# Attention's PSUM banks split three and three, the scan's w products in states 8 to 14, and loops written out

## The chip, the cores and the metric

The kernel runs on one core of one Trainium2 chip, as one program for a whole two-layer network in fp32 (TensorE partly reads its operands as fp32r, a form of fp32 that it multiplies faster). The metric is the time of one execution on the device, in microseconds (us). The core's engines have queues of their own and meet by semaphores: TensorE (PE; PEld is its weight load), VectorE (DVE), ScalarE (ACT), GpSimd (POOL) and SyncE (SP), which issues most DMAs here. PSUM, the memory that TensorE writes to, has eight banks.

## The reference, cut to what matters

```python
x = layernorm(x + attention(x, Wq, Wk, Wv, Wo))          # x: (4, 1024, 512), 16 heads of 32, rotary, causal
x = layernorm(x + ffn(x, w1, w2, w3))                    # weights quantised to -1, 0, 1; hidden 1408
x = layernorm(x + mamba(x, ...))                         # 1024 channels, 16 states each
x = layernorm(x + moe(x, router_w, w1, v1, w2))          # 64 experts, top 8

# the selective scan inside mamba, for every token t, channel d, state n:
dA = exp(dt_t[:, :, None] * A[None])
h  = h * dA + (dt_t * u_t)[:, :, None] * B_t[:, None, :]
y  = einsum('bdn,bn->bd', h, C_t)
y  = (y + u * D) * silu(z)                               # the gate

# attention: softmax(mask(q k^T / sqrt(32))) v, then Wo
```

## The kernel before

The phases follow each other behind barriers: attention (L57 on), FFN (L577), front (L866: projections and convolution of the Mamba layer), scan (L1295), route (L1598), experts, final. Each phase writes out the program of each engine; all order is that of the engines' queues as the code emits them.

**Attention** goes over four batches (`turn`), three in a device-side loop (`Fori`) and the last one written out. A turn has four groups of four heads. For each group PE computes transposed scores in 12 rounds (`attend`, L408: a round is one pair of a block of 512 queries and a tile of 128 keys). In a round it makes the next round's four scores, one per head (`scores`, L427), each into its own PSUM bank sc_T; ACT takes the exp (L340); PE multiplies the probabilities with V into o_acc and with ones into l_acc (`values`, L437). The softmax's maxima come from a first pass for the group ahead: 48 pieces (`piece`, L396 and L399) in two banks called misc, which DVE reduces (L517), spread over rounds 3 to 9 (`PIECES_IN`, `some`). After round 10 PE transposes the column of maxima (`turn_max`, L405), ACT negates it (`negate_max`, L323), and SP sends it into the stacked queries (`send_max`). The two misc banks are used in turn, too, by the projections of Q, K and V (L376, L384) and the output projection of the batch (stage D, L480), whose result DVE adds to x (L548) and normalises. A score waits for the exp that last read its bank; a use of misc waits for whoever read the use two before.

**The scan** has 16 units (four batches, two halves of time, two halves of the channels) of 16 states. A state n of a unit has, on POOL, an input `sc_hb = sc_w * B_n` (L1417); on ACT four decays (L1451); on DVE four scans along time (L1556); then PE turns the result (L1489), ACT weighs it by C (L1441), and PE adds it up in y_acc (L1495). There are four slots of sc_hb, so POOL runs some states ahead. sc_w = dt * xs for the next unit is made by POOL in four products (`weigh`, L1407) between the inputs of this unit; the first of them waits until dt, xs and sz of the next unit are loaded. Those tiles have two buffers each. DVE gates a finished unit in state 2 of the unit behind it (L1539: sz = y_acc * sz, after each of that state's four scans); SP then stores the gated sz, waits for the store, and issues the loads of the unit after next into the buffers that came free:

```python
# POOL, after the input of state n (L1420)
c, rest = divmod(n - WEIGH_AT, WEIGH_EVERY)
if rest == 0 and 0 <= c < GROUP: weigh(<the next unit>, c)
# SP, for unit i (L1378 on)
sp.wait_ge(gated, (unit_no(b, i) + 2) * GROUP)
...
sp.dma_start(piece(yg_d, b, i), sz[:, i % 2]).then_inc(stored[i % 2], 16)
...
sp.wait_ge(stored[i % 2], ...); load(b + (i + 2) // UNITS, (i + 2) % UNITS)
```

FFN, front, route and experts have device-side loops over chunks, batches or pairs of experts, with a first or last pass written out.

Of the kernel before, what the change touches and what calls it, by code (L numbers as in the profile page):

```python
# [13 lines left out]
P = 128  # L14
# [42 lines left out]
def attention_phase(nc, x, xT, wqT, wkT, wvT, woT, cos, sin, x1):  # L57
# [21 lines left out]
    HIGH_STEP = 2  # L79
    assert sum(PIECES_IN) == len(PIECES) and len(PIECES_IN) == ROUNDS  # L80
# [33 lines left out]
    assert n_uses % 2 == 0  # L114

# [6 lines left out]

    def emptied(b, u):

        return b * (n_uses // 2) + (u - LEAD + 1) // 2 + 2

    assert LEAD % 2 == 1

    with ExitStack() as ctx:
# [22 lines left out]
        misc = [ps(f"misc{i}", [P, BANK]) for i in range(2)]  # L152
        sc_T = [ps(f"sc_T{h}", [P, BANK]) for h in range(HG)]
# [5 lines left out]
        misc_free = [sem(f"misc_free{i}") for i in range(2)]  # L159
# [23 lines left out]
        def _(sp):  # L183
# [11 lines left out]
            def send_max(b, j, v):  # L195

                sp.wait_ge(misc_free[v % 2], emptied(b, v))
# [33 lines left out]
            with sp.Fori(0, B - 1) as b:  # L231
                turn(b, False)
            turn(B - 1, True)
# [4 lines left out]
        def _(pool):  # L238
# [48 lines left out]
            with pool.Fori(0, B - 1) as b:  # L287
                turn(b, False)
            turn(B - 1, True)

        @block.scalar
        def _(act):
            act.sem_inc(misc_free[0], 2)
            act.sem_inc(misc_free[1], 1)
# [3 lines left out]
            def take(b, j, half, u):  # L298
# [4 lines left out]
                for qk in range(2):  # L303
                    act.wait_ge(misc_full, filled(b, u + qk))
                    act.activation(raw[:, qk, half * BANK:(half + 1) * BANK], misc[(u + qk) % 2][:],
                                   ACT.Copy).then_inc(misc_free[(u + qk) % 2], 1)

            def take_values(b, u, tiles=range(QT)):
                for t in tiles:
                    act.wait_ge(misc_full, filled(b, u + t))  # L310
                    act.activation(v_all[:, t, :], misc[(u + t) % 2][:], ACT.Copy).then_inc(misc_free[(u + t) % 2], 1)
# [6 lines left out]
            def negate_max(b, j, v):  # L318
# [4 lines left out]
                act.activation(max_row[:], misc[v % 2][0:HG * QT, 0:P], ACT.Copy, scale=-1.0).then_inc(misc_free[v % 2], 1)  # L323

            def turn(b, last):
                for stage, i, u in schedule(last)[0]:
# [4 lines left out]
                    if stage == "C":  # L331
                        g, more = i // QB, not (last and i // QB == GROUPS - 1)
                        for s, (qb, kt) in enumerate(STEPS[i % QB]):
# [4 lines left out]
                            for h in range(HG):  # L338
                                act.wait_ge(sc_full, r * HG + h + 1)
                                act.activation(probs[:, round_of(i, s) % 2, h, q0:], sc_T[h][:, q0:], ACT.Exp, scale=SCALE)\  # L340
# [3 lines left out]
                            if more and round_of(i, s) % ROUNDS == ROW_ROUND:  # L344
# [16 lines left out]
            with act.Fori(0, B - 1) as b:  # L361
                turn(b, False)
            turn(B - 1, True)

        @block.tensor
        def _(pe):
# [4 lines left out]
            def project(b, j, half, u):  # L371

                for qk in range(2):
                    pe.wait_ge(misc_free[(u + qk) % 2], emptied(b, u + qk - 2))
                    for k in range(KD):
                        last = pe.matmul(misc[(u + qk) % 2][:], (w_q, w_k)[qk][:, k, (j % GROUPS) * P:(j % GROUPS + 1) * P],  # L376
# [3 lines left out]
            def values_of(b, u):  # L380
                for t in range(QT):
                    pe.wait_ge(misc_free[(u + t) % 2], emptied(b, u + t - 2))
                    for k in range(KD):
                        last = pe.matmul(misc[(u + t) % 2][:], x_T[:, k, t * P:(t + 1) * P], w_v[:, k, :], start=k == 0, stop=k == KD - 1)  # L384
                    last.then_inc(misc_full, 1)

            def piece(b, j, n, v):

                h, qt, k0, nk = PIECES[n]
                bank = misc[v % 2]  # L390
# [4 lines left out]
                pe.wait_ge(misc_free[v % 2], emptied(b, v - 2))  # L395
# [6 lines left out]
            def turn_max(b, j, v):  # L402
                pe.wait_ge(max_done, b * GROUPS + j + 1)
                pe.wait_ge(misc_free[v % 2], emptied(b, v - 2))
                pe.transpose(misc[v % 2][0:HG * QT, 0:P], max_col[:].rearrange("p h t -> p (h t)"), ident[:])\  # L405
                  .then_inc(misc_full, 1)

            def attend(b, i, u, more):  # L408
# [5 lines left out]
                if i == 0:  # L414

                    for v in (-2, -1):
                        pe.wait_ge(misc_free[v % 2], emptied(b, v))

                def scores(s, heads):
                    qb, kt = steps[s]  # L420
                    r = b * TURN_ROUNDS + round_of(i, s)
                    q0 = max(0, kt * P - qb * BANK)
                    diagonal = kt * P >= qb * BANK
                    for h in heads:

                        pe.wait_ge(exp_done, r * HG + h + 1)
                        last = pe.matmul(sc_T[h][:, q0:], k_st[:, g % 2, h, kt * P:(kt + 1) * P],  # L427
                                         q_st[:, g % 2, h, qb * BANK + q0:(qb + 1) * BANK], start=True, stop=not diagonal)
                        if diagonal:
                            last = pe.matmul(sc_T[h][:, q0:q0 + P], ident_b[:], mask_T[:], start=False, stop=True)  # L430
# [11 lines left out]
                for s in range(len(steps)):  # L442
# [21 lines left out]
            def turn(b, last):  # L464
                for stage, i, u in schedule(last)[0]:
# [9 lines left out]
                    if stage == "D":  # L475
                        pe.wait_ge(block_done, b * BLOCKS + BLOCKS + 1)
                        for t in range(QT):
                            pe.wait_ge(misc_free[(u + t) % 2], emptied(b, u + t - 2))
                            for k in range(GROUPS):
                                done = pe.matmul(misc[(u + t) % 2][:], out_T[:, k, t * P:(t + 1) * P], w_o[:, k, :],  # L480
# [13 lines left out]
            with pe.Fori(0, B - 1) as b:  # L494
                turn(b, False)
            turn(B - 1, True)

        @block.vector
        def _(dve):
            dve.sem_inc(block_done, 1)  # L500
            def exchange(b, j, u):
# [5 lines left out]
                for qk in range(2):  # L507

                    dve.wait_ge(misc_free[(u + qk) % 2], emptied(b, u + qk))
# [3 lines left out]
            def piece_max(b, n, v):  # L513
# [3 lines left out]
                dve.tensor_reduce(dst, misc[v % 2][:, 0:nk], AX, ALU.max).then_inc(misc_free[v % 2], 1)  # L517

            def join_max(b, v):

                for w in (v - 1, v):
                    dve.wait_ge(misc_free[w % 2], emptied(b, w))
# [3 lines left out]
            def turn(b, last):  # L526
                for stage, i, u in schedule(last)[0]:
# [15 lines left out]
                    if stage == "D":  # L543
                        for t in range(QT):
# [3 lines left out]
                            dve.tensor_tensor(r, misc[(u + t) % 2][:], r, ALU.add).then_inc(misc_free[(u + t) % 2], 1)  # L548
                            dve.wait_ge(misc_free[(u + t) % 2], emptied(b, u + t))
# [14 lines left out]
            with dve.Fori(0, B - 1) as b:  # L564
# [1784 lines left out]
```

## Time and profile before

| | us |
|---|---|
| three runs | 4990.62, 5001.35, 5009.61 (median 5001.35) |
| the profiled execution | 5005.33 |
| its span, first to last instruction | 5003.8 |
| attention (0 to 1376) | 1376 |
| FFN (to 1980) | 604 |
| front (to 2683) | 703 |
| scan (to 4276) | 1593 |
| route, experts, final | 298, 341, 89 |

The bounds of the stages are read from the timeline and rounded. Over the whole span PE is busy 80%, DVE 57%, ACT 45%, POOL 41%, and TensorE's mean granted clock is 0.905 of full speed. These are averages over stages with different limits; the rows below go stage by stage.

### The profile page before, as it was taken

Reading aid. Unit: us, or ns where it says so; the run is one execution under the profiler, and the core shown is the slowest. Engines: PE = TensorE matmul, PEld = TensorE weight load, DVE = VectorE, ACT = ScalarE, POOL = GpSimd, SP = SyncE. Lnnn points to the kernel's source line nnn. Section 1 sums busy time; section 2 is a strip of 40 time slices with the busy share of each in tenths; the row PEclk is TensorE's granted clock in tenths of the full one; section 3 lists DMA queues with packets and bytes.
Section 4 is the critical chain, followed back from the end, with each engine's and each line's share of the span. In section 5 each row is a group of like instructions: output and inputs, shape, how many; then the busy total and the mean of one; then the engine's idle time right before and its main releaser. Section 6 shows DMA issues by size and latency. Waiting matters only on the chain. (4 is left out here: it accounts for less than half of the span.)

```text
span 5003.8 us, 62615 instructions
## 1 busy us (share of the span) xinstructions
PE 3999.9 (80%) x21463; PEld 2609.4 (52%) x21463; DVE 2873.5 (57%) x4125; ACT 2269.1 (45%) x4056; POOL 2060.3 (41%) x1028
## 2 busy tenths in 40 slices
PE   8999999999869997999964776777677769794661
PEld 3444444444357775655643655665566547583220
DVE  2553554535442223477877877887688869485115
ACT  1332323323232222254454876887688869331120
POOL 4331323303012221022226867886788769430231
PEclk8999999999989998999986988999899989896786
DMA  3111221211120002122214112022110110465997
GB/s 110 58 41 56 69 85 43 52 59 52 44 93 18 34 34 85 70 98 96 93 70 144 51 66 87 35 68 76 60 68 35 68 68 10 154 234 175 283 306 240
DMA packets 186765, 448.35 MB, mean 90 GB/s; under 512 B 18208, under 2 KB 19872, under 8 KB 185984
## 3 DMA queue, kind: packets, MB, share of 16 engines
q1 hardware_dynamic: 164016, 376.33, 22.3%
q0 software_dynamic: 18256, 60.19, 4.2%
q10 hardware_dynamic: 4224, 8.39, 0.4%
q8 instruction: 151, 2.47, 0.2%
q14 instruction: 118, 0.97, 0.1%
HBM read 266.31 MB, written 127.94 MB: 79 GB/s over the span
## 5 line engine op out<-in xcount | busy, mean ns | idle before, releaser
L1417 POOL TENSOR_TENSOR sc_hb<-sc_w,sc_b_all 128x2048 f32<-128x2048 f32 x256 | 1154.6, 4546 | 18.2 <-DMA sc_b_all<-bc_d 15.7
L1489 PE MATMUL sc_turn<-sc_ident,sc_hb 128*128 128x128 f32 x4096 | 671.1, 288 | 417.5 <-ACT sc_h_T L1441 202.6
L1451 ACT ACTIVATE sc_decay<-sc_dt,sc_a_neg 128x512 f32<-128x512 f32 x1024 | 802.6, 784 | 338.3 <-DVE sc_hb L1556 334.0
L1441 ACT ACTIVATE sc_h_T<-sc_turn,sc_c_col 128x512 f32<-128x512 f32 x1024 | 793.6, 775 | 20.2 <-PE sc_turn L1489 17.7
L1489 PEld LDWEIGHTS sc_turn<-sc_ident,sc_hb 128*128 128x128 f32 x4096 | 453.0, 144 | 640.9 <-ACT sc_h_T L1441 365.1
L1556 DVE TENSOR_TENSOR_SCAN sc_hb<-sc_decay,sc_hb 128x512 f32<-128x512 f32 x512 | 604.9, 1216 | 174.3 <-POOL sc_hb L1417 159.2
L1556 DVE TENSOR_TENSOR_SCAN sc_hb<-sc_decay,sc_state,sc_hb 128x512 f32<-128x512 f32 x512 | 613.9, 1265 | 154.0 <-POOL sc_hb L1417 146.5
L1495 PE MATMUL sc_y_acc<-sc_ident,sc_h_T 128*128 128x128 f32 x4096 | 617.5, 279 | 0.0
L1495 PEld LDWEIGHTS sc_y_acc<-sc_ident,sc_h_T 128*128 128x128 f32 x4096 | 496.7, 145 | 0.1
L340 ACT ACTIVATE at_probs<-at_sc_T 128x512 f32<-128x512 f32 (+3 forms) x768 | 319.0, 503 | 272.9 <-PE at_sc_T L430 223.1
L517 DVE TENSOR_REDUCE at_part_max<-at_misc 128x1 f32<-128x512 f32 (+3 forms) x512 | 287.8, 587 | 107.8 <-PE at_misc L399 52.1
L517 DVE TENSOR_REDUCE at_max_col<-at_misc 128x1 f32<-128x128 f32 (+3 forms) x256 | 120.2, 487 | 358.4 <-PE at_misc L399 357.7
L396 PE MATMUL at_misc<-at_k_st,at_q_st 96*128 96x512 f32 (+3 forms) x768 | 298.9, 431 | 15.7 <-DVE at_part_max L517 7.0
L667 POOL TENSOR_TENSOR ff_hl<-ff_hid,ff_hh 128x512 fp32r<-128x512 f32 x88 | 113.5, 1290 | 474.5 <-ACT ff_hh L700 474.5
L263 POOL TENSOR_TENSOR at_raw<-at_raw,at_cos 128x1024 f32<-128x1024 f32 x32 | 75.9, 2373 | 548.5 <-DVE at_high L511 548.5
L823 DVE TENSOR_TENSOR ff_hid<-ff_up,ff_gate 128x512 f32<-128x512 f32 x88 | 60.8, 691 | 389.6 <-ACT ff_gate L695 389.6
L427 PE MATMUL at_sc_T<-at_q_st,at_k_st 97*128 97x512 f32 (+3 forms) x768 | 263.8, 416 | 10.5 <-DMA at_q_st<-at_max_row 5.6
L1010 POOL TENSOR_SCALAR fr_series<-fr_soft 128x512 f32<-128x512 f32 x56 | 55.1, 984 | 519.2 <-ACT fr_soft L1076 326.8
L396 PEld LDWEIGHTS at_misc<-at_k_st,at_q_st 96*128 96x128 f32 x768 | 149.7, 197 | 204.9 <-DVE at_part_max L517 93.3
L1143 PE MATMUL fr_ring<-fr_xh,fr_wh 128*128 128x512 f32 x512 | 218.9, 427 | 29.1 <-ACTq L1097 23.2
L1407 POOL TENSOR_TENSOR sc_w<-sc_dt,sc_xs 128x512 f32<-128x512 f32 x60 | 76.6, 1277 | 341.5 <-DMA sc_sz<-sz_d 341.5
L1143 PE MATMUL fr_ring<-fr_xl,fr_wh 128*128 128x512 f32 x512 | 207.5, 405 | 0.0
(258 smaller groups left out, 7078.2 us busy)
## 6 DMA issues: line engine op xcount, KB each, us to landing
ex_w<-in_w SPq DMA_DIRECT2D x32, 1536.0 KB, 9.8
sc_b_all<-bc_d SPq DMA_DIRECT2D x32, 1024.0 KB, 12.2
ex_w<-in_w SPq DMA_DIRECT2D x32, 768.0 KB, 14.9
at_q_st<-at_high SPq DMA_DIRECT2D x128, 128.0 KB, 3.4
sz_d<-fr_sz SPq DMA_DIRECT2D x64, 256.0 KB, 2.0
xs_d<-fr_xs SPq DMA_DIRECT2D x64, 256.0 KB, 2.0
dt_d<-fr_soft SPq DMA_DIRECT2D x64, 256.0 KB, 2.1
sc_dt<-dt_d SPq DMA_DIRECT2D x16, 1024.0 KB, 5.1
```

The source lines that it names most:

```text
L340: act.activation(probs[:, round_of(i, s) % 2, h, q0:], sc_T[h][:, q0:], ACT.Exp, scale=SCALE)\
L396: last = pe.matmul(bank[:, 0:nk], q_st[0:STACK, j % 2, h, qt * P:(qt + 1) * P], k_st[0:STACK, j % 2, h, k0:k0 + nk], start=True, stop=not ...
L427: last = pe.matmul(sc_T[h][:, q0:], k_st[:, g % 2, h, kt * P:(kt + 1) * P], q_st[:, g % 2, h, qb * BANK + q0:(qb + 1) * BANK], start=True, ...
L517: dve.tensor_reduce(dst, misc[v % 2][:, 0:nk], AX, ALU.max).then_inc(misc_free[v % 2], 1)
L667: pool.tensor_tensor(hl[:, slot(j, m)], hid[:, slot(j, m)], hh[:, slot(j, m)].bitcast(F32), ALU.subtract).then_inc(hl_done, 1)
L1143: last = pe.matmul(ring[u % RING][:], w[:, k, col:col + P], part[:, k], start=k == 0 and w is wh and part is xh, stop=k == KD - 1 and w is wl)
L1417: pool.tensor_tensor(hb[:, n % STATE_SLOTS], w[:, i % 2], b_all[:, i // 2, n].unsqueeze(1).broadcast_to([P, GROUP, CHUNK]), ALU.mult)\
L1441: act.activation(h_T[:, (n * BLOCKS + k) % TURN_SLOTS], turn_b[k % 2][:], ACT.Copy, scale=c_col[:, i // 2, k, n:n + 1]).then_inc(h_T_done, 1)
L1451: act.activation(decay[c % 2][:], dt[:, i % 2, c], ACT.Exp, scale=a_neg[:, i % 2 * GROUP + c, n:n + 1]).then_inc(decay_done, 1)
L1489: last = pe.transpose(turn_b[k % 2][:, c], hb[:, n % STATE_SLOTS, c, k * P:(k + 1) * P], ident[:])
L1495: last = pe.matmul(y_acc[c][:, k * P:(k + 1) * P], h_T[:, (n * BLOCKS + k) % TURN_SLOTS, c], ident[:], start=False, stop=n == N_ST - 1 and ...
L1556: dve.tensor_tensor_scan(hb[:, n % STATE_SLOTS, c], decay[c % 2][:], hb[:, n % STATE_SLOTS, c], state[:, i % 2 * GROUP + c, n:n + 1] if i ...
```

## The change

- Attention: misc gets three banks and the transposed scores three; both rotate, a score by its running number. So a score waits for the exp three scores before it (it was four), and a use of misc for the reader three uses before (it was two). The quarters of a round's pieces move: scores 0 and 1, quarter 0, score 2, quarter 1, score 3, values into o_acc, quarter 2, values into l_acc, quarter 3. ACT's `negate_max` comes after the exps of round 11 and not of round 10. DVE's join of the maxima waits for all three banks.
- Scan: `weigh` is emitted behind the inputs of states 8, 10, 12 and 14, not 2, 6, 10 and 14.
- The loops of the computing engines in attention, FFN, front, route and experts, and SP's in attention, become Python loops, so that every pass is written out. SP's other loops stay.

The core of the diff:

```diff
+    MISC, SC = 3, 3
...
+    def bank_of(b, u):
+        return (b * n_uses + u - LEAD) % MISC
     def emptied(b, u):
-        return b * (n_uses // 2) + (u - LEAD + 1) // 2 + 2
+        return (b * n_uses + u - LEAD) // MISC + 2
+    def score_of(b, ci, step, h):
+        return (b * TURN_ROUNDS + round_of(ci, step)) * HG + h
...
-        misc = [ps(f"misc{i}", [P, BANK]) for i in range(2)]
-        sc_T = [ps(f"sc_T{h}", [P, BANK]) for h in range(HG)]
+        misc = [ps(f"misc{i}", [P, BANK]) for i in range(MISC)]
+        sc_T = [ps(f"sc_T{i}", [P, BANK]) for i in range(SC)]
...
-                            if more and round_of(i, s) % ROUNDS == ROW_ROUND:
+                            if more and round_of(i, s) % ROUNDS == ROW_ROUND + 1:
                                 negate_max(b, g + 1, u + sum(PIECES_IN[round_of(i, 0) % ROUNDS:]))
...
-                        pe.wait_ge(exp_done, r * HG + h + 1)
+                        pe.wait_ge(exp_done, score_of(b, i, s, h) + 1 - SC + HG)
...
-                    for q, heads in enumerate((range(HG // 2), range(HG // 2, HG))):
+                    for q, heads in enumerate(((0, 1), (2,), (3,))):
                         if s + 1 < len(steps):
                             scores(s + 1, heads)
-                        some(q)
+                        if q < 2:
+                            some(q)
...
-                for w in (v - 1, v):
+                for w in range(v - MISC + 1, v + 1):
...
-            with dve.Fori(0, B - 1) as b:
-                turn(b, False)
-            turn(B - 1, True)
+            for b in range(B):
+                turn(b, b == B - 1)
...
-            with pool.Fori(0, CHUNKS // 2) as pair:
+            for pair in range(0, CHUNKS // 2):
...
-GATE_AT, WEIGH_AT, WEIGH_EVERY = 2, 2, 4
+GATE_AT, WEIGH_AT, WEIGH_EVERY = 2, 8, 2
```

## Rows read from the trace of the kernel before

**Rows 1.** By stretch: length; busy us (instructions) of PE, PEld, DVE, ACT, POOL; PEclk; DMA.

```profile
117.60:446.60 329.00, 313.08 (x1670) 146.95 (x1669) 161.21 (x268) 106.33 (x238) 90.91 (x64) 0.98 0.21 59
...
1104.20:1376.00 271.80, 240.07 (x1445) 112.46 (x1443) 130.89 (x211) 93.04 (x216) 46.10 (x36) 0.93 0.15 44
...
2683.00:4276.00 1593.00, 1169.28 (x8320) 936.30 (x8320) 1255.77 (x1220) 1232.26 (x2052) 1226.04 (x316) 0.89 0.18 62
```

**Rows 2.** Waits: engine, line; waited for; us in total, times, longest.

```profile
POOL sc_w L1407 <- DMA sc_sz<-sz_d: 341.5, 15, 25.2
ACT sc_decay L1451 <- DVE sc_hb L1556: 334.0, 67, 23.5
DVE sc_hb L1556 <- POOL sc_hb L1417: 305.8, 16, 23.0
```

**Rows 3.** Timeline: start us, us, engine, line, operation, [idle before <-releaser]; POOL.

```profile
3109.35 1.26 POOL L1407 TENSOR_TENSOR sc_w<-sc_dt,sc_xs 128x512 f32<-128x512 f32 x1 [23.38 <-DMA sc_sz<-sz_d]
```

**Rows 4.** Timeline of DVE in the same unit of the scan.

```profile
3088.51 0.68 DVE L1539 TENSOR_TENSOR sc_sz<-sc_y_acc,sc_sz 128x512 f32<-128x512 f32 x1
...
3115.09 1.22 DVE L1556 TENSOR_TENSOR_SCAN sc_hb<-sc_decay,sc_hb 128x512 f32<-128x512 f32 x1 [20.77 <-POOL sc_hb L1417]
```

**Rows 5.** One line's instructions, the gate: ns min/median/max, first and last start.

```profile
L1539 DVE TENSOR_TENSOR sc_sz<-sc_y_acc,sc_sz x64: 659/663/692, 2785.0 to 4272.3; 128x512 f32<-128x512 f32 x64
```

**Rows 6.** Timeline of DVE in the last unit of the scan.

```profile
4197.28 0.67 DVE L1539 TENSOR_TENSOR sc_sz<-sc_y_acc,sc_sz 128x512 f32<-128x512 f32 x1
4197.86 1.27 DVE L1556 TENSOR_TENSOR_SCAN sc_hb<-sc_decay,sc_state,sc_hb 128x512 f32<-128x512 f32 x1
...
4203.18 27.12 DVE L1556 TENSOR_TENSOR_SCAN sc_hb<-sc_decay,sc_state,sc_hb 128x512 f32<-128x512 f32 x23
```

**Rows 7.** Timeline of POOL in the last units of the scan.

```profile
4157.52 18.07 POOL L1417 TENSOR_TENSOR sc_hb<-sc_w,sc_b_all 128x2048 f32<-128x2048 f32 x4
...
4213.99 9.05 POOL L1417 TENSOR_TENSOR sc_hb<-sc_w,sc_b_all 128x2048 f32<-128x2048 f32 x2 [0.24 <-PE sc_turn L1489]
...
4227.95 4.54 POOL L1417 TENSOR_TENSOR sc_hb<-sc_w,sc_b_all 128x2048 f32<-128x2048 f32 x1 [0.21 <-PE sc_turn L1489]
4232.70 4.54 POOL L1417 TENSOR_TENSOR sc_hb<-sc_w,sc_b_all 128x2048 f32<-128x2048 f32 x1 [0.21 <-PE sc_turn L1489]
```

**Rows 8.** Table by stretch, the scan's first unit.

```profile
2690.70:2774.30 83.60, 68.06 (x469) 54.98 (x470) 75.29 (x79) 72.88 (x122) 77.90 (x21) 0.88 0.30 102
```

**Rows 9.** Table by stretch, FFN's last iteration of the loop and the pass behind it.

```profile
1687.20:1823.80 136.60, 130.42 (x561) 104.62 (x561) 34.57 (x64) 36.47 (x59) 28.38 (x22) 0.98 0.09 31
1823.80:1960.40 136.60, 128.84 (x545) 102.97 (x546) 33.36 (x62) 36.43 (x57) 28.36 (x22) 0.98 0.07 24
```

**Rows 10.** Costliest groups: count; busy us, mean ns; idle before, what ended most.

```profile
L396 PE MATMUL at_misc<-at_k_st,at_q_st 96*128 96x512 f32 (+3 forms) x768 | 298.9, 431 | 15.7 <-DVE at_part_max L517 7.0
```

**Rows 11.** Waits of attention's four turns alone.

```profile
PEld at_misc L396 <- DVE at_part_max L517: 85.3, 153, 0.8
...
PEld at_sc_T L427 <- ACT at_probs L340: 38.2, 81, 1.4
...
PEld at_sc_T L427 <- DMA at_q_st<-at_max_row: 6.1, 2, 3.3
```

**Rows 12.** Timeline of ACT at two places of attention's second turn.

```profile
479.36 1.06 ACT L316 ACTIVATE at_high<-at_raw 128x1024 fp32r<-128x1024 f32 x1 [3.57 <-POOL at_raw L267]
...
503.38 0.27 ACT L323 ACTIVATE at_max_row<-at_misc 32x128 fp32r<-32x128 f32 x1 [5.14 <-PE at_misc L405]
```

**Rows 13.** Timeline of PE at two places of attention's second turn.

```profile
504.39 0.43 PE L437 MATMUL at_o_acc<-at_probs,at_v_all 128*32 128x128 f32 x8 [1.13 <-ACT at_probs L340]
...
717.52 5.49 PE L480 MATMUL at_misc<-at_w_o,at_out_T 128*128 128x512 f32 x6 [3.43 <-DVE at_x_tok L548]
```

**Rows 14.** Table by stretch, attention's lead-in and the projection of its second turn.

```profile
72.10:107.60 35.50, 28.64 (x81) 16.62 (x79) 24.99 (x48) 2.71 (x3) 22.00 (x16) 0.59 0.38 89
...
704.00:718.00 14.00, 10.39 (x17) 4.52 (x18) 1.24 (x3) 0.00 (x0) 0.46 (x1) 0.74 0.85 223
```

More of the change, by code:

```diff
@@ L286, in _ @@
                 stack_part(pool, j, PARTS - 1, stacked_p)
-            with pool.Fori(0, B - 1) as b:
-                turn(b, False)
-            turn(B - 1, True)
+            for b in range(B):
+                turn(b, b == B - 1)
         @block.scalar
         def _(act):
-            act.sem_inc(misc_free[0], 2)
-            act.sem_inc(misc_free[1], 1)
+            for free in misc_free:
+                act.sem_inc(free, 1)
             act.sem_inc(exp_done, HG)
@@ L360, in _ @@
             negate_max(0, 0, -1)
-            with act.Fori(0, B - 1) as b:
-                turn(b, False)
-            turn(B - 1, True)
+            for b in range(B):
+                turn(b, b == B - 1)
         @block.tensor
@@ L381, in values_of @@
                 for t in range(QT):
-                    pe.wait_ge(misc_free[(u + t) % 2], emptied(b, u + t - 2))
+                    pe.wait_ge(misc_free[bank_of(b, u + t)], emptied(b, u + t - MISC))
                     for k in range(KD):
-                        last = pe.matmul(misc[(u + t) % 2][:], x_T[:, k, t * P:(t + 1) * P], w_v[:, k, :], start=k == 0, stop=k == KD - 1)
+                        last = pe.matmul(misc[bank_of(b, u + t)][:], x_T[:, k, t * P:(t + 1) * P], w_v[:, k, :], start=k == 0, stop=k == KD - 1)
                     last.then_inc(misc_full, 1)
@@ L493, in _ @@
             turn_max(0, 0, -1)
-            with pe.Fori(0, B - 1) as b:
-                turn(b, False)
-            turn(B - 1, True)
+            for b in range(B):
+                turn(b, b == B - 1)
         @block.vector
@@ L563, in _ @@
             join_max(0, -2)
-            with dve.Fori(0, B - 1) as b:
-                turn(b, False)
-            turn(B - 1, True)
+            for b in range(B):
+                turn(b, b == B - 1)
 HID = 1408
@@ L710, in _ @@
             magnitudes(2)
-            with act.Fori(0, CHUNKS // 2 - 1) as pair:
+            for pair in range(0, CHUNKS // 2 - 1):
                 turn(pair)
@@ L778, in _ @@
             pe.wait_ge(quantized, 4)
-            with pe.Fori(0, CHUNKS // 2 - 1) as pair:
+            for pair in range(0, CHUNKS // 2 - 1):
                 turn(pair)
@@ L851, in _ @@
             quantize(2)
-            with dve.Fori(0, CHUNKS // 2 - 1) as pair:
+            for pair in range(0, CHUNKS // 2 - 1):
                 turn(pair)
@@ L1018, in turn @@
                         begin(chunk_no(b, h) * KC + t, t % 2, t, e_t)
-            with pool.Fori(0, B - 1) as b:
+            for b in range(0, B - 1):
                 turn(b)
@@ L1122, in _ @@
             turn(0, first=True)
-            with act.Fori(1, B) as b:
+            for b in range(1, B):
                 turn(b)
@@ L1193, in _ @@
             turn(0, first=True)
-            with pe.Fori(1, B) as b:
+            for b in range(1, B):
                 turn(b)
@@ L1268, in _ @@
             turn(0, first=True)
-            with dve.Fori(1, B) as b:
+            for b in range(1, B):
                 turn(b)
@@ L1732, in split @@
                     pool.dma_start(second[b], zeros[:]).then_inc(zeroed, 16)
-            with pool.Fori(0, B - 1) as b:
+            for b in range(0, B - 1):
                 for h in range(HALVES):
@@ L1797, in _ @@
             turn(0, first=True)
-            with act.Fori(1, B - 1) as b:
+            for b in range(1, B - 1):
                 turn(b)
@@ L1872, in _ @@
             turn(0, first=True)
-            with pe.Fori(1, B) as b:
+            for b in range(1, B):
                 turn(b)
@@ L1963, in _ @@
             turn(0, first=True)
-            with dve.Fori(1, B) as b:
+            for b in range(1, B):
                 turn(b)
@@ L2039, in _ @@
             act.wait_ge(const_made, 4)
-            with act.Fori(0, PAIRS // TURN) as q:
+            for q in range(0, PAIRS // TURN):
                 for s in range(TURN):
@@ L2099, in _ @@
             turn(0, first=True)
-            with pool.Fori(1, PAIRS // TURN - 1) as q:
+            for q in range(1, PAIRS // TURN - 1):
                 turn(q)
@@ L2111, in _ @@
             pe.transpose(row_b[:], sel[:].rearrange("e g c -> e (g c)"), ident[0:EXPERTS, 0:EXPERTS]).then_inc(rows_turned, 1)
-            with pe.Fori(0, PAIRS // TURN) as q:
+            for q in range(0, PAIRS // TURN):
                 def turn(s):
@@ L2215, in _ @@
             turn(0, True)
-            with dve.Fori(1, PAIRS // TURN) as q:
+            for q in range(1, PAIRS // TURN):
                 turn(q)
```

52 lines of the change are left out of this document (24 added, 28 removed).

## The prediction, made before the change was run

> **What bounds the kernel now.** I read the table by stage first [rows 1]. The order of the stages is fixed, so each must be judged by its own limit. In attention TensorE (PE) is busy 313.1 of the 329.0 us of a turn, at a granted clock of 0.98: PE-bound, with 15.9 us idle in a turn to be won at most. In the scan no engine is full: of 1593 us ACT, VectorE (DVE) and POOL are each busy some 1226 to 1256, and the clock is 0.89. Three engines that stop together ask for a common cause, so the waits come next [rows 2]. POOL's product sc_w (`weigh`, L1407) waits 341.5 us for the load of sc_sz, in 15 waits of up to 25.2 us; DVE's scans wait 305.8 us for POOL's sc_hb; ACT's decays wait 334.0 us for DVE. The three sums are one stall, handed on. The timeline shows it: POOL idles 23.4 us before `weigh` at 3109.35 [rows 3], DVE runs dry and idles 20.8 us until 3115.09 [rows 4].
>
> Why is the load late? DVE's first gate (L1539) of this unit starts at 3088.51 [rows 4]; the gates make SP store the gated tile and then refill that buffer. POOL asks for the refill straight behind state 2 and gets it 20.8 us after the gate (3109.35 − 3088.51). Other units differ little: the longest wait exceeds this one by 1.8 us [rows 2, 3].
>
> **Scan.** The change puts the four `weigh` calls behind states 8, 10, 12 and 14 rather than 2, 6, 10 and 14. Nothing is added or removed; POOL's queue holds the same 16 inputs and 4 products a unit. Only what stands behind the wait moves: inputs 3 to 8 no longer queue behind the load.
>
> The unit without the stall is seen in the trace: the last one has nothing to weigh. There POOL's inputs follow each other at 4.75 us, 4227.95 to 4232.70 [rows 7], waiting 0.21 us each for the others, so POOL isn't the limit. A gate adds 0.58 us to DVE and ACT behind it (4197.28 to 4197.86 on DVE, where the next scan starts; I take it from the spacing of the gates [rows 6]). A unit without stall thus takes 16 × 4.75 + 4 × 0.58 = 78.3 us. POOL's own work with `weigh` is below that: four inputs take 18.07 us [rows 7] and a product 1.26 [rows 3], 19.3 together or 77.3 a unit.
>
> A unit now: first gates at 2785.0 [rows 5] and 4197.28 [rows 6] are 14 units apart, 1412.3 / 14 = 100.9 us. Saved: 14 × (100.9 − 78.3) = 316 us. The first unit takes 83.6 us [rows 8] with no gates in it; 16 × 4.75 = 76.0, and I take 6 of the 7.6 us, since its start has a ramp. The last has nothing to lose. **Scan: −322 us.**
>
> Does the load arrive in time? In the last unit POOL ends the input of state 8 at 4213.99 + 9.05 = 4223.0 [rows 7], 25.8 us after the first gate at 4197.28 [rows 6]. The load needs 20.8, at the longest 22.6 us: a margin of 3 to 5. Each us past it first eats POOL's lead. That lead: 23 scans from 4203.18 take 27.12 us [rows 6], the first of them the unit's 13th, so state 8 begins 20 scans later, at 4226.8, 3.8 us behind its input. The closer spacing costs lead: a pair of inputs with a product takes 2 × 4.52 + 1.26 = 10.3 us against 9.5 for the others, so four pairs lose 3.2 and leave 0.6. Tight, but the ten states behind win it back at 0.21 us each plus the four gates. Should 0.6 not hold, POOL pays some 0.7 us a unit, 10 in all. Ends of the scan: −338 (all 7.6 us, and a unit by POOL's 77.3) to −300.
>
> **Loops written out.** The same instructions in the same order; what goes is the branch. FFN's iterations, one in the loop and the last one, which is written out already, take 136.6 us each [rows 9]. The Trainium skill (Runtime: NRT & Kernel Launch, "Instruction fetch mechanics") says that a taken branch whose target isn't at hand makes the engine fetch before it goes on, and so favours unrolling; by it the sum would fall a little further. The two rows, equal to 0.1 us, show no such gain. **0**; ±5 for whatever the longer code fetches is my guess.
>
> **Attention.** Five things move. Each stands beside PE, which is the bound.
> - ACT's `negate_max` (L323) waits 5.14 us for PE's transpose with four finished scores queued behind it [rows 12]; PE then waits 1.13 us for those exps [rows 13]. Behind them, it costs PE nothing: 15 × 1.13 = 17. The row of maxima leaves later by about as much, which the groups with no projection in between feel (two waits of the scores for that DMA now, 6.1 us [rows 11]): 2 back. −15.
> - The output projection: PE stands 3.43 us until DVE has emptied a bank at the end of each batch [rows 13], because DVE waits for x. A third bank lets the third tile run; three turns count, the last one's tail is DVE's. −10.
> - Maximum pieces: the weight loads of L396 wait 85.3 us for part_max [rows 11], mostly under the matmul before. 153 × 0.431 [rows 10] is 66, so some 19 us could be felt; the sister waits on max_col are alike and fewer. Ends 0 and −28. In the rounds before exp(7) the gain is swallowed: ACT waits 3.57 us for POOL's rotation there [rows 12] and the scores behind it stand. I take −13, and +5 for that place, where three score banks let PE run one score less ahead.
> - Lead-in: 48 pieces between 72.1 and 107.6 with PE busy 28.6 of 35.5 us and DVE 25.0 [rows 14]. Between 0 and −10.5 (DVE full); I take −6.
> - Three score banks: the fourth score of a round waits for the exp of the first. Now a score's load waits 38.2 us in 81 waits, 0.47 each [rows 11]. In the rounds with no or few pieces between (6 of 12, 16 groups: 96) nothing covers it. 0 to 0.47 each; with the exps as short as they are in the small rounds I take 0.2: +19.
>
> **Attention: −15 − 10 − 13 + 5 − 6 + 19 = −20**, ends −58 and +25.
>
> **Sum.** 5005.3 (profiled) − 322 − 20 = 4663; the profiled run is 4 us above the median of the three, so 4659.
>
> **Rivals.**
> 1. The load is late after all. For: 3 us of margin. Against: POOL's clock starts with the same gate. If it lands 4 us later, 14 × (4 − 3) + 10 for lost lead costs 24: 4683.
> 2. Attention loses: three score banks cost all of 0.47 a round and the pieces give nothing, +25: 4704. Against: PE has pieces to run in half of the rounds.
> 3. The change doesn't do what it says: another engine turns out to wait for the same load, or the four products in one cluster stall DVE as long as now. About 5000. Against: nobody but `weigh` and the next unit reads these tiles, and the next unit is 47 us off (78 − 31).
> 4. **Slower: PE's clock in attention.** The one stretch where PE cycles through few banks with a wait behind each, the lead-in, had a granted clock of 0.59 [rows 14], near the lower level of 1.2 GHz, against 0.98 in the turns [rows 1], and the projection behind its 3.4 us pause 0.74 [rows 14]. Were the shorter cycle of three score banks to bring the turns to that 0.74, a turn's 313.1 us become 313.1 × 0.98 / 0.74 = 415, +102 in three turns and, from 240 at 0.93, +62 in the last: +368, 5047. It decides below about 0.76. Against: the turns hold 0.98 through 81 such waits. The Trainium skill (TensorE: Matmul & The Clock Gate, "A second HAM failure mode: psum-queue depth-cycling") tells of this: cycling through PSUM banks left PE idle briefly between groups, and the clock went back and forth. The rows of the turns don't show it yet.
>
> **Chances.** Forecast 0.72 (4620 to 4680); rival 1, 0.08; rival 2, 0.08; better than 4620 0.04; rival 3, 0.03; rival 4, 0.04; 0.01 elsewhere, slower. A measurement tells about 0.5%, 25 us. Faster 0.92, same 0.03, slower 0.05. With the ends of the terms the range is 4618 to 4704, which leaves 0.12 out.
>
> **What would show it.** In the scan: no wait of `weigh` on sc_sz beyond some us, first gates about 78 us apart, the stage near 1270 us, its clock back near 0.98. If `weigh` still waits, rival 1; if DVE waits for POOL in short pieces, the lead was too small. In attention: a turn near 324 us; no wait of o_acc for the exps of the last round; more waits of scores on ACT; no 3.4 us in the projection. FFN's 136.6 us unchanged. A clock of the turns below 0.9 would be rival 4.

## The result, and the profile after

The changed kernel takes 4673.1 us (median of four runs, 4668.9 to 4679.5) against 5003.2 before (4990.6 to 5009.6): a ratio of 0.934, 95% interval 0.932 to 0.937. Timed once more beside an experiment below, it gave 4672.0 (4665.2 to 4683.0), ratio 0.933 (0.932 to 0.935). 4659 was forecast, in a range of 4618 to 4704.

The forecast comes out by its largest term, and misses in the next. The table by stretch of the changed kernel, in the order of [rows 1] (attention's four turns, then the scan; each stretch begins with the same instruction as before):

```profile
109.20:440.80 331.60, 317.15 (x1671) 147.43 (x1669) 158.72 (x268) 107.50 (x237) 90.85 (x64) 0.97 0.21 58
440.80:768.20 327.40, 312.40 (x1671) 145.42 (x1669) 158.57 (x268) 108.78 (x238) 90.92 (x64) 0.98 0.21 59
768.20:1098.90 330.70, 315.71 (x1671) 146.53 (x1669) 158.72 (x268) 108.77 (x238) 90.87 (x64) 0.97 0.21 58
1098.90:1370.70 271.80, 242.27 (x1445) 112.60 (x1443) 129.06 (x211) 96.23 (x216) 45.72 (x35) 0.93 0.15 40
2680.20:3948.10 1267.90, 1144.27 (x8320) 907.49 (x8320) 1246.01 (x1219) 1225.45 (x2051) 1228.07 (x316) 0.99 0.23 77
```

The scan's stage fell from 1593 to 1268 us, by 325, with nearly the same busy times as in [rows 1] and a clock of 0.99 instead of 0.89. Attention's first turn begins 8.4 us earlier than in [rows 1] (the lead-in), but the three whole turns take 989.7 us where they took 986.6, and the last one 270.8 where it took 266.4 (its row above runs on into FFN, as that of [rows 1] does). So attention ends 0.9 us earlier than before, at 1369.7 and not at 1370.6 us. Its end is here, and in all that follows, the point 0.7 us before the first instruction of FFN. Of the 20 us forecast there nothing is left in this profile, and 9 us in that of the kernel's second timing.

In the scan, the changed kernel has no wait of `weigh` (L1407) at all. In this order: one line's instructions (the gate), the timeline of DVE at two gates, that of POOL, and the waits:

```profile
L1539 DVE TENSOR_TENSOR sc_sz<-sc_y_acc,sc_sz x64: 665/669/692, 2776.5 to 3944.5; 128x512 f32<-128x512 f32 x64
```

```profile
3090.56 0.67 DVE L1539 TENSOR_TENSOR sc_sz<-sc_y_acc,sc_sz 128x512 f32<-128x512 f32 x1
...
3869.42 0.67 DVE L1539 TENSOR_TENSOR sc_sz<-sc_y_acc,sc_sz 128x512 f32<-128x512 f32 x1
```

```profile
3105.36 9.06 POOL L1417 TENSOR_TENSOR sc_hb<-sc_w,sc_b_all 128x2048 f32<-128x2048 f32 x2 [0.24 <-PE sc_turn L1489]
3114.37 1.28 POOL L1407 TENSOR_TENSOR sc_w<-sc_dt,sc_xs 128x512 f32<-128x512 f32 x1
```

```profile
ACT sc_decay L1451 <- DVE sc_hb L1556: 33.7, 66, 8.6
...
DVE sc_hb L1556 <- POOL sc_hb L1417: 6.2, 1, 6.2
```

First gates are (3869.42 − 2776.5) / 14 = 78.1 us apart, where [rows 5, 6] gave 100.9 and the forecast 78.3. The gate at 3090.56 is its unit's second; the first, 1.7 us before it, lies 25.5 us ahead of the product at 3114.37, and 25.8 was forecast. DVE's waits for POOL, 305.8 us in [rows 2], are 6.2, one wait at the phase's start.

In attention the waits have changed places. Waits of the turns of the changed kernel, beside [rows 11]:

```profile
PEld at_sc_T L428 <- ACT at_probs L343: 67.7, 148, 1.8
...
PE at_sc_T L428 <- ACT at_probs L343: 28.9, 43, 1.6
...
PEld at_misc L398 <- DVE at_part_max L518: 8.3, 30, 0.3
```

The pieces' weight loads waited 85.3 us for part_max; now 8.3. The scores' waits for the exps went up, from 38.2 us to 67.7. A third bank was taken from one wait and given to the other. But that alone doesn't explain the loss; the timeline of the first group does. ACT's in one fence, PE's in the next, then the table by stretch:

```profile
143.23 1.06 ACT L319 ACTIVATE at_high<-at_raw 128x1024 fp32r<-128x1024 f32 x1 [3.59 <-POOL at_raw L271]
144.19 2.04 ACT L343 ACTIVATE at_probs<-at_sc_T 128x512 f32<-128x512 f32 x4
```

```profile
144.82 0.51 PE L428 MATMUL at_sc_T<-at_q_st,at_k_st 97*128 97x512 f32 x1 [1.44 <-ACT at_probs L343]
```

```profile
143.00:144.00 1.00, 0.38 (x3) 0.06 (x1) 1.00 (x3) 0.77 (x1) 1.00 (x2) 1.00 0.00 0
144.00:145.00 1.00, 0.18 (x1) 0.18 (x1) 0.30 (x1) 1.00 (x3) 1.00 (x1) 1.00 0.00 0
145.00:146.00 1.00, 1.00 (x9) 0.16 (x9) 0.00 (x0) 1.00 (x3) 1.00 (x2) 1.00 0.00 0
146.00:147.00 1.00, 1.00 (x7) 0.50 (x3) 0.00 (x0) 0.23 (x1) 1.00 (x1) 0.57 0.00 0
147.00:157.00 10.00, 10.00 (x37) 4.07 (x36) 4.39 (x8) 2.39 (x4) 0.83 (x1) 0.50 0.01 2
```

This is the place of 479.36 us in [rows 12], one turn earlier: ACT's `split` of the rotated rows (it copies their upper part, as fp32r, to at_high) waits 3.6 us for POOL, with the exps of four finished scores behind it. Before, PE had a fourth score bank and went on; its wait there was 0.20 us, for DVE:

```profile
479.23 0.50 PE L396 MATMUL at_misc<-at_k_st,at_q_st 96*128 96x512 f32 x1 [0.20 <-DVE at_part_max L517]
```

Now the fourth score needs the bank of the first, so PE stands 1.44 us, in the other groups 1.04 to 1.08; and soon after it resumes, the granted clock falls here to 0.50, the level of 1.2 GHz, for some 13 us.

### The profile page after: what moved, and what is told of

It reads as the page before. It is cut to its first block and busy times, and to the rows that moved or that the text cites. A ratio compares the mean times of both kernels' runs of the same rounds, so it can differ in the third digit from the quotient of the medians.

```text
span 4677.8 us, 57925 instructions
## 1 busy us (share of the span) xinstructions
PE 3975.8 (85%) x21463; PEld 2576.9 (55%) x21463; DVE 2854.9 (61%) x4125; ACT 2252.7 (48%) x4040; POOL 2062.2 (44%) x1028
## 5 line engine op out<-in xcount | busy, mean ns | idle before, releaser
L1451 ACT ACTIVATE sc_decay<-sc_dt,sc_a_neg 128x512 f32<-128x512 f32 x1024 | 826.3, 807 | 38.0 <-DVE sc_hb L1556 33.7
L1441 ACT ACTIVATE sc_h_T<-sc_turn,sc_c_col 128x512 f32<-128x512 f32 x1024 | 816.6, 798 | 2.6 <-PE sc_turn L1489 2.0
L1489 PE MATMUL sc_turn<-sc_ident,sc_hb 128*128 128x128 f32 x4096 | 660.0, 284 | 119.0 <-ACT sc_h_T L1441 54.9
L1489 PEld LDWEIGHTS sc_turn<-sc_ident,sc_hb 128*128 128x128 f32 x4096 | 442.0, 141 | 346.8 <-ACT sc_h_T L1441 220.1
L1495 PE MATMUL sc_y_acc<-sc_ident,sc_h_T 128*128 128x128 f32 x4096 | 598.6, 273 | 0.0
L1495 PEld LDWEIGHTS sc_y_acc<-sc_ident,sc_h_T 128*128 128x128 f32 x4096 | 478.4, 141 | 0.1
L518 DVE TENSOR_REDUCE at_part_max<-at_misc 128x1 f32<-128x512 f32 (+3 forms) x512 | 277.4, 585 | 129.0 <-PE at_misc L401 80.0
L428 PE MATMUL at_sc_T<-at_q_st,at_k_st 97*128 97x512 f32 (+3 forms) x768 | 292.7, 426 | 40.1 <-ACT at_probs L343 28.9
L398 PE MATMUL at_misc<-at_k_st,at_q_st 96*128 96x512 f32 (+3 forms) x768 | 293.6, 436 | 1.8 <-DVE at_max_col L518 1.3
L398 PEld LDWEIGHTS at_misc<-at_k_st,at_q_st 96*128 96x128 f32 x768 | 153.0, 203 | 179.9 <-issue 161.8
L428 PEld LDWEIGHTS at_sc_T<-at_q_st,at_k_st 97*128 97x128 f32 x768 | 151.0, 198 | 121.9 <-ACT at_probs L343 67.7
```

The lines of the kernel that those rows point to most:

```text
L398: last = pe.matmul(bank[:, 0:nk], q_st[0:STACK, j % 2, h, qt * P:(qt + 1) * P], k_st[0:STACK, j % 2, h, k0:k0 + nk], start=True, stop=not ...
L428: last = pe.matmul(sc_T[score_of(b, i, s, h) % SC][:, q0:], k_st[:, g % 2, h, kt * P:(kt + 1) * P], q_st[:, g % 2, h, qb * BANK + q0:(qb + ...
L518: dve.tensor_reduce(dst, misc[bank_of(b, v)][:, 0:nk], AX, ALU.max).then_inc(misc_free[bank_of(b, v)], 1)
L1441: act.activation(h_T[:, (n * BLOCKS + k) % TURN_SLOTS], turn_b[k % 2][:], ACT.Copy, scale=c_col[:, i // 2, k, n:n + 1]).then_inc(h_T_done, 1)
L1451: act.activation(decay[c % 2][:], dt[:, i % 2, c], ACT.Exp, scale=a_neg[:, i % 2 * GROUP + c, n:n + 1]).then_inc(decay_done, 1)
L1489: last = pe.transpose(turn_b[k % 2][:, c], hb[:, n % STATE_SLOTS, c, k * P:(k + 1) * P], ident[:])
```

## The experiments

The attention runs are compared round by round. The table is worked out from the traces: from the first matmul of `values` in a round to that in the next, summed over the 15 groups that have a group behind them, as the difference to the kernel before, in us. "Lead" is the shift of the very first one. Round 11 holds the projections behind it, and the output projection at a batch's end. Where the code is the same, a round agrees within 0.1 us in the sum, but for round 10 of e2_loops (0.14 us less in each group of the three turns that were a loop); rounds 0, 2, 3 and 11, where DMAs are waited for, vary by some us, and so do rounds in which the clock falls.

```
                     lead     0     1     2     3     4     5     6     7     8     9    10    11
changed              -8.0   3.7   4.0  -1.7   5.0  -6.8   7.2   7.9  -2.0  -1.0   3.2 -17.6   2.4
changed, second run  -9.4   5.6   4.0  -1.6   5.0  -6.8   7.2   0.6  -4.0  -1.0   3.2 -17.6   2.5
e2_loops              1.7  -0.2   0.0  -1.4   0.0  -0.1   0.0   0.0   0.0   0.0   0.0  -1.6   2.1
e3_negate             2.4  -2.6   0.0  10.2   9.3   2.7   2.6   0.0   0.0   0.0   0.0 -17.6   7.9
e8_split_later      -10.0   2.4   4.0  -1.6   5.0  -6.9 -12.0  -2.1  -4.0  -1.0   3.2 -17.6   2.7
e13_misc_2            0.6   5.1   4.0  -1.7   5.0   4.2   3.6   1.9   4.5   2.5   4.0 -17.6  12.7
e14_before_split      0.5   0.3   0.0   0.1   0.0   2.6   0.0   0.0   0.1   0.0   0.0   0.0   1.7
e15_banks_2_4        -1.1   2.3   0.0   2.9   1.6   2.6   0.0   0.1   0.0   0.0   0.0 -17.6   8.1
e16_old_order        -9.9   4.0   4.0  -1.6   6.9   2.9 -13.8  -1.4  -3.9  -3.0   3.2 -17.6   2.5
```

Times of single runs scatter by some 10 us; much of it comes from the experts' stage, which took 344.8 to 358.9 us in the ten traces with its loop written out, and 338.6 to 350.3 in the four with the loop. So stages are compared, not totals.

**The scan's edit alone** (kernel before, one line):

```diff
-GATE_AT, WEIGH_AT, WEIGH_EVERY = 2, 2, 4
+GATE_AT, WEIGH_AT, WEIGH_EVERY = 2, 8, 2
```

> The kernel before with the scan's edit alone (w products behind states 8 to 14). Theory: it carries nearly the whole gain. In the changed kernel first gates are 78.0 us apart against 100.9 before, 14 units, and the first unit loses its stall of 5.7 us: 14 x 22.9 + 5 = about 325 us off, a time near 4678, with attention's turns at the 329 us of before and no wait of the products on the load. Rival: part of the gain in the scan needs another edit (the written-out loops ahead of it); then first gates stay above 79 us apart and the time above 4690.

Measured: 4668.3 us, beside 5011.6 for the kernel before on the same chip; attention ends at 1370.4 us, `weigh` has no wait on the load, and first gates are 78.1 us apart, (3871.23 − 2778.3) / 14. One line carries the whole gain; the rest of the change, as it stands, gives nothing in the total that can be told from nought.

**The loops alone** (kernel before, all loops as in the diff above, nothing else).

> The kernel before with the loops written out and nothing else. Theory: nothing, a time within 10 us of before; the turns of attention 329 us, FFN and front within 4 us of before, experts within 6. Rival (a taken branch costs a fetch that the engine stands for): attention, FFN, front, route and experts fall together by over 10 us.

Measured: 4999.4 us beside 5011.6. By stage, in the trace: attention ends 0.8 us earlier, FFN takes 600.6 us instead of 603.4, front and route are within 0.5, experts 346.7 instead of 350.3. No fall of 10 us. The Trainium skill (Runtime: NRT & Kernel Launch, "Instruction fetch mechanics") says that a taken branch can make the engine fetch first; here that is worth less than the scatter.

**When must POOL ask?** Products behind states 4, 6, 8, 10 (changed kernel, `WEIGH_AT` 4):

> The changed kernel with the w products behind states 4, 6, 8 and 10 instead of 8, 10, 12 and 14. Theory: what counts is when POOL asks for the load, against when it lands. POOL ends the input of state 4 about 17.4 us into a unit (25.8 us after the first gate for state 8, less four states of 4.75, plus the 10.6 us from the unit's start to its first gate), the load lands 31.4 us in, so POOL waits 14 us, of which its lead covers 3.8: a unit gets some 10 us longer, first gates 88 us apart and not 78.0, the time some 145 us above the changed kernel's. Rival: the load isn't what the products waited for in the old place, but the cluster of products is what helps; then first gates stay at 78 us.

Measured: 4872.9 us, 200 above the changed kernel; first gates (4067.22 − 2772.5) / 14 = 92.5 us apart, where 88 were expected. The wait itself was as expected (the waits, this kernel):

```profile
POOL sc_w L1407 <- DMA sc_sz<-sz_d: 218.3, 14, 16.2
```

15.6 us a unit. What was wrong is the cover: POOL's lead of 3.8 us takes nothing off. A unit is POOL's own 77.3 us plus its wait, 92.9, within 0.4 us of what was measured. The same sum gives the kernel before: 77.3 + 24 (the waits of [rows 2] less the short first one, over 14) = 101.3, measured 100.9. The likely reason, not shown by itself, is that a lead must be won back in each unit, and POOL has but 0.7 us a unit to do it.

**A tighter cluster** (changed kernel, products behind states 10 to 13):

```diff
-GATE_AT, WEIGH_AT, WEIGH_EVERY = 2, 8, 2
+GATE_AT, WEIGH_AT, WEIGH_EVERY = 2, 10, 1
```

> The changed kernel with the w products behind states 10, 11, 12 and 13, one behind each input. Theory: POOL's lead is 3.8 us; four products in a row with three inputs between cost it 4 x 1.26 less three times 0.21 of slack, 4.4 us, so DVE waits some 0.6 us in each unit: first gates 78.6 us apart, up to 9 us in all. Rival: the lead is larger, or the wait falls beside another; then 78.0 us as in the changed kernel. If the lead is smaller than thought, over 79 us.

Measured: 4680.4 us; first gates (3865.94 − 2772.3) / 14 = 78.12 us apart, against 78.07; the waits have

```profile
DVE sc_hb L1556 <- POOL sc_hb L1417: 10.3, 15, 6.3
```

That is 14 waits of 0.3 us each beside the one at the start. The mechanism is there at half the size forecast, and the unit gets 0.05 us longer; what takes up the rest isn't shown.

**The negation alone** (kernel before):

```diff
-                            if more and round_of(i, s) % ROUNDS == ROW_ROUND:
+                            if more and round_of(i, s) % ROUNDS == ROW_ROUND + 1:
                                 negate_max(b, g + 1, u + sum(PIECES_IN[round_of(i, 0) % ROUNDS:]))
```

> The kernel before with the negation of the maxima moved behind the exps of round 11, and nothing else. Theory: the idle of 1.13 us in front of the last values of a group goes in 15 groups, 17 us off attention, and up to 2 come back where the row of maxima is waited for: attention ends near 1355 and not at 1371. Rival: the wait only moves to the next group's first scores, which need that row; attention ends within 5 us of before.

Measured: attention ends at 1384.4 us, 13.8 later than before. Round 10 gives back 17.6 us, as forecast, and rounds 2 to 5 and 11 lose more. Two of its waits:

```profile
PE at_misc L396 <- DMA at_k_st<-at_low: 10.9, 10, 1.8
PEld at_sc_T L427 <- DMA at_q_st<-at_max_row: 8.8, 2, 4.9
```

The first was 1.5 us in 3 waits before. On SP the DMAs of the maxima (`send_max`) come ahead of those that stack the rows of the group after next, for which the first piece of that group's maxima waits. They don't leave later than before. In this order PE's transpose of the maxima and SP's first DMA of them, before and in this run:

```profile
502.98 0.28 PE L405 MATMUL at_misc<-at_ident,at_max_col 128*32 128x128 f32 x1
503.67 2.77 SPq L199 DMA_DIRECT2D at_q_st<-at_max_row  x4
```

```profile
504.45 0.28 PE L405 MATMUL at_misc<-at_ident,at_max_col 128*32 128x128 f32 x1
505.14 2.74 SPq L199 DMA_DIRECT2D at_q_st<-at_max_row  x4
```

Both times the DMA starts 0.69 us behind the transpose: the negation had waited for the transpose anyhow, and the exps now use that wait. It is PE that comes 1.2 us earlier, to DMAs that land when they did (the last one of the stack 18.7 to 20.0 us behind the start of round 10, before 18.8 to 20.1, in the 11 groups without an output projection behind them). So the rival was right that the wait moves, but most of it goes to the pieces; that of the next group's first scores only grows from 6.1 us [rows 11] to 8.8. The stops of PE are followed by stretches at half clock again: in five groups one of rounds 3 and 4 grows by 1.7 to 3.1 us, and by nothing in the others. In the changed kernel the pieces' wait is 0.8 us: rounds 11, 0 and 1 with three score banks take 0.9 us longer (0.38 + 0.25 + 0.27 in nearly every group), which gives the DMAs time.

That the changed kernel has the negation late isn't a choice, by the way: with three score banks the fourth score of round 11 waits for that round's first exp, which would stand behind the negation, which waits for a transpose behind that score on PE. This follows from the code; it wasn't tried on the chip.

**The split one round later** (changed kernel):

```diff
-    HIGH_STEP = 2
+    HIGH_STEP = 3
```

> The changed kernel with ACT's split of the rotated rows one round later (behind the exps of the seventh round of the group instead of the sixth, counted from nought). In the changed kernel ACT waits 3.6 us there for POOL's rotation, PE then stands 1.44 us before the fourth score (144.82 us), and the granted clock is 0.50 from 147 to 156 us; four groups lose 1.4 to 5.8 us so. Theory: the stop of PE behind that wait is what drops the clock; with the split later no such stop, no half clock in the middle of a group, rounds 5 to 7 some 13 us shorter in sum, and attention ends near 1356. Rival: the clock drops because PE cycles through fewer score banks with a short wait at each; then the half clock stays in the same number of places and attention ends within 4 us of the changed kernel's 1370.

Measured: 4640.9 us, attention ends at 1334.2 us, 35.5 earlier than in the changed kernel. Rounds 5 to 7 sum to −18.1 where the changed kernel has +13.1: 31 us, some 19 of it the 1.3 us that round 5 loses in each of the 14 groups with such a split, where PE stood, and 12 the clock. The theory had 13 us: it counted the groups with the half clock and not the stop in the others. The place costs less in the other profiles with the changed kernel's attention, where rounds 5 to 7 sum to +3.8 (the second run), +2.4 (e10) and +7.2 (e11): 20 to 25 us, as the clock takes less. At the same place the trace now shows, ACT's timeline and the table by stretch:

```profile
142.21 1.99 ACT L319 ACTIVATE at_high<-at_raw 128x1024 fp32r<-128x1024 f32 x2
145.55 1.80 ACT L343 ACTIVATE at_probs<-at_sc_T 128x512 f32<-128x512 f32 x3 [1.35 <-PE at_sc_T L431]
```

```profile
145.00:150.00 5.00, 5.00 (x36) 2.21 (x34) 3.98 (x8) 2.28 (x4) 3.06 (x2) 1.00 0.01 3
150.00:160.00 10.00, 10.00 (x73) 5.25 (x73) 6.62 (x15) 3.24 (x8) 0.00 (x0) 1.00 0.00 0
```

The split finds its rows ready, its exps don't wait for it, and the clock holds 1.00 with the same three score banks and their short waits. So the rival falls: not the cycling through banks drops the clock here, but a stop of PE of 1.0 to 1.4 us; and it does so in some groups only (four of 14 in one profile of the changed kernel, two in the second: rounds 6 and 7 have +7.9 and −2.0 against +0.6 and −4.0).

**The same in the kernel before:**

> The kernel before with ACT's split one round later and nothing else. Theory: with four score banks PE didn't stop behind the split (0.2 us at that place, and for another reason), so attention ends within 5 us of 1370. Rival: the split held up rounds 5 and 6 there too, as it does in the changed kernel, where moving it gave 1.3 us a group without counting the clock: attention ends near 1351.

Measured: 5003.1 us beside 4994.6; attention ends at 1376.2 us, 5.6 later and just past what was expected, of which 2.6 lie in round 4 of one group. Rounds 5 to 7, where the rival had its gain, change by 0.1 us in sum. With four score banks the place cost PE nothing; it became a cost through the change.

**The third misc bank** (the version of e8, `MISC, SC = 2, 3`):

> The version with the split one round later, with two misc banks in place of three (three score banks kept, one bank unused). Theory: the third misc bank gave 8 us in the lead-in, 3.4 in each of three output projections, and one and a half us in the maximum pieces of each of 15 groups: attention ends some 40 us later, near 1374 and not at 1334. Rival: the pieces were not held up by their banks, and only lead-in and projections count: attention ends near 1352.

Measured: attention ends at 1402.4 us, 68 later than with three. Lead-in 10.6, round 11 with the output projections 10.0, rounds 4 to 9 together 43.4, or 2.9 us a group where one and a half were expected. Its waits have L398's loads back near the level of [rows 11] (the second was 50.6 us before, too):

```profile
PEld at_misc L398 <- DVE at_part_max L518: 74.2, 166, 0.8
PEld at_misc L398 <- DVE at_max_col L518: 50.6, 90, 0.8
```

**Two and four banks in the old order, all else as in e8** (`MISC, SC = 2, 4`):

> Two misc and four score banks in the old order of emission, with all the rest of the changed kernel (negation moved, w products, loops) and the split one round later. Theory: with two misc banks the pieces wait for DVE (with three score banks they cost 2.9 us a group more), the projections and the lead-in lose 20 us, and the later negation holds up the stack DMAs behind it on SP; only the score waits of 0.9 us a group go. Attention ends between 1370 and 1390, some 40 us or more behind the three and three banks. Rival: four score banks make up for it; attention ends within 10 us of 1334.

Measured: 4682.5 us, attention ends at 1369.5 us, 35 later than e8. Just below the lower end of the expectation. Its waits for the stacking DMAs are back too, which e13, with three score banks, doesn't have:

```profile
PEld at_misc L398 <- DMA at_k_st<-at_low: 8.7, 10, 2.0
PE at_misc L398 <- DMA at_k_st<-at_low: 3.6, 8, 1.5
```

**The order of emission** (the version of e8, scores 2 and 3 together again):

```diff
-                    for q, heads in enumerate(((0, 1), (2,), (3,))):
+                    for q, heads in enumerate(((0, 1), (2, 3))):
```

> Three and three banks and the split one round later, but the old order of emission: scores 0 and 1, a quarter of the pieces, scores 2 and 3, a quarter. Theory: the order is there for three score banks, since score 3 waits for the exp of score 0 of its round right behind score 2; without a quarter of pieces between (and with one between o and l instead) rounds 4 to 9 get up to 0.5 us longer each, attention ends 10 to 45 us later than 1334. Rival: PE has enough other work, and the order is worth nothing: within 5 us of 1334.

Measured: 4661.4 us, attention ends at 1344.6 us, 10.4 later, just at the low end of the expectation. Round 4 lost 9.8 us, 1.5 in each of seven groups and nothing in the others; the other rounds stay within 2. The order helps, less than was thought.

**Both timed on one chip:**

> The changed kernel as it is, timed beside the next one. All theories: about 4673, attention ending between 1360 and 1370, with the half clock in the middle of some groups.

> The changed kernel with the split one round later, timed. Theory: 30 us (0.6%) below the changed kernel, as in the look, near 4643, since neither PE's stop behind the split nor the half clock after it is left. Rival: the look was a lucky one, and over several runs the two lie within 10 us.

Measured: the changed kernel 4672.0 us (4665.2 to 4683.0), ratio 0.933; with the later split 4645.4 us (4641.8 to 4650.3), ratio 0.927 (0.926 to 0.929) to the kernel before. The two sets of four runs don't overlap. The version with the later split beats both kernels; its turns, in the table by stretch:

```profile
108.30:428.50 320.20, 309.11 (x1669) 144.46 (x1668) 158.49 (x268) 107.91 (x237) 91.20 (x64) 0.99 0.22 60
428.50:748.90 320.40, 310.15 (x1671) 145.01 (x1669) 158.49 (x268) 109.32 (x238) 91.23 (x64) 0.99 0.22 60
748.90:1072.30 323.40, 312.60 (x1671) 146.10 (x1669) 158.46 (x268) 109.67 (x238) 91.24 (x64) 0.98 0.21 59
```

About 320 us against 329 before: the attention edits have their worth, once that place is out of the way. In the profiles of these two timed kernels attention ends at 1361.3 and 1339.4 us, 22 apart.

## Why the prediction came out as it did

- **Scan, −322 us.** Measured −325 for the stage, a unit of 78.1 us where 78.3 were worked out. The reading that three waits are one, and that the last unit shows the time without it, held. One part of the working didn't: POOL's lead as a cushion against a late load. e10 shows that a unit is POOL's 77.3 us plus its wait. So rival 1 was mispriced: a load 4 us late, 1 past the margin, would by this sum make a unit 77.3 + 1 = 78.3 us against 78.1 and cost 3 us, not 24; a much later one would cost all of its lateness past the margin but 0.8 us a unit, with nothing taken off for the lead.
- **Loops, 0.** No stage moved beyond its scatter. In the experts the ten traces with the loop written out have a mean of 352 us and the four with it 344; the ranges overlap, so a loss of some us there is neither shown nor excluded.
- **Attention, −20 us. This failed**, at −0.9 us in the profile shown and −9 in the second. The step is the "+5 for that place". The price of the place where ACT waits for POOL's rotation was taken as PE being one score less ahead: 5 us. Measured, by e8 against the changed kernel, it is 31 us, and 20 to 25 by the other profiles: PE stands 1.0 to 1.4 us in each of 14 groups, and the half clock follows in some. That the clock may fall behind a stop was in rival 4, as one large case for all of attention; it happened in the small, behind one kind of stop, and the term should have carried it. The trace of before had the pattern. The prediction read the 0.74 of 704 to 718 us [rows 14] as standing behind the 3.43 us pause; in fact the half clock comes twice, behind a stop of 4.28 us that ends at 704.18 and behind the pause that ends at 717.52:

```profile
704.00:708.00 4.00, 3.81 (x5) 1.76 (x6) 0.05 (x1) 0.00 (x0) 0.46 (x1) 0.50 0.92 282
710.00:716.00 6.00, 4.09 (x10) 1.52 (x8) 0.00 (x0) 0.00 (x0) 0.00 (x0) 1.00 0.96 213
718.00:722.00 4.00, 4.00 (x6) 1.42 (x6) 2.88 (x9) 0.59 (x2) 0.00 (x0) 0.50 0.17 66
```

- Its partner in the pair, the pieces' −13, was too small: with that place out of the way, rounds 4 to 8 gain 6.9 + 12.0 + 2.1 + 4.0 + 1.0 = 26 us (e8), at the end of the bounds, 0 to −28. The forecast had written off rounds 4 to 6, and they hold most of it. The two errors cancel in part, by luck: rounds 4 to 8 of the changed kernel come to +5.3 us (−4.0 in the second profile), where the pair had −8.
- The negation's 17 us was 17.6 in round 10, but 7.9 come back in round 11 (e3) where 2 were forecast, so that some −10 stands for −15. "The row of maxima leaves later" was wrong: it leaves when it did, and PE comes sooner. What stands behind `send_max` on SP was missed; alone the move loses 13.8 us (e3).
- The other attention terms held: the projections' −10 is 10.0 by e13, the lead-in's −6 was −8. Three score banks, +19, cost 3.7 + 4.0 + 5.0 + 3.2 = 16 in rounds 0, 1, 3 and 9, and 0.38 in most groups' round 11, some 4.
- The total came within 14 us since the scan is nearly all of it. The range, 4618 to 4704, isn't the sum of the ends given for the terms, which would be 4605 to 4726; the measured time lies in both.
- Rival 4, the clock at 0.74 over whole turns, didn't come: the turns kept 0.97 to 0.98. The Trainium skill's rule (TensorE: Matmul & The Clock Gate, "A second HAM failure mode: psum-queue depth-cycling") ties it to short idle times between groups of matmuls; here the timed version with the later split has 131 such waits of the scores' loads, 47.6 us in sum or 0.36 us each, and its turns hold 0.98 to 0.99.

## What to carry to other kernels

When several engines share one idle gap, find the queue in which work that doesn't need the late data stands behind a wait that does, and move the wait, not the data; on an engine that is nearly full, every us of such a wait lengthens the period one for one, whatever lead its buffers allow. When a buffer is taken from one engine, list every place where the engine that empties it waits for a third one: a stop that the lost buffer covered comes out there, at the price of the stop and of the clock behind it. And an engine that is freed of one wait comes sooner to the next thing that it needs: look when that lands, before the gain is counted (1.2 us a group won at the negation, and most of it stood out again before DMAs that land as late as ever).

## What the runs showed that was not expected

- A stop of PE of 1.44 us, after 12 us in which it was busy without a break at clock 1.00, was followed, soon after it resumed, by some 13 us at 0.50. Of the stops of 1.04 to 1.08 us at the same place in 13 other groups of the same run, three were followed by such a stretch and ten were not; which ones differs from run to run.
- The rounds of attention in which nothing waits for a DMA and the clock holds repeat within 0.03 us from group to group and from run to run, so that edits worth 0.1 us a round can be read from one profile each.
- The scan now has three engines at their limit together. One unit of the changed kernel, table by stretch, with the columns of [rows 1]:

```profile
2874.30:2952.30 78.00, 71.37 (x521) 56.45 (x520) 78.00 (x69) 76.36 (x129) 76.97 (x21) 1.00 0.15 54
```

DVE is busy for all of the 78.00 us, POOL for 76.97, ACT for 76.36: hardly any wait is left in this unit to be taken away.
